# Every fourth token as a group, a third staging slot, values two groups ahead and early loads between stages, in a four-stage attention kernel

### What does this kernel compute?

```python
def enc(W1, b1, g, be, W2, b2):
    h = gelu(layernorm(x @ W1.T + b1, g, be))
    return (h @ W2.T + b2).reshape(Bsz, N, D)
sr = enc(er...); si = enc(ei...)
qr = heads(sr @ Wq_r.T + bq_r)        # likewise qi, kr, ki, vr, vi
ar = einsum('bhnd,bhmd->bhnm', qr, kr) + einsum('bhnd,bhmd->bhnm', qi, ki)
ai = einsum('bhnd,bhmd->bhnm', qi, kr) - einsum('bhnd,bhmd->bhnm', qr, ki)
w = softmax(sqrt(ar**2 + ai**2 + 1e-8) * HD**-0.5)
out_r = einsum('bhnm,bhmd->bhnd', w, vr); out_i = einsum('bhnm,bhmd->bhnd', w, vi)
attn_r = out_r @ Wo_r.T + bo_r; attn_i = out_i @ Wo_i.T + bo_i
R = einsum('bnd,ned->bne', attn_r, int_Wr) - einsum('bnd,ned->bne', attn_i, int_Wi)
I = einsum('bnd,ned->bne', attn_r, int_Wi) + einsum('bnd,ned->bne', attn_i, int_Wr)
# interference of the four (R, I), measurement, layer norm, and the tower:
y = relu(relu(concat([z, x]) @ W_top1 + b_top1) @ W_top2 + b_top2) @ W_top3
```

### What was edited?

- Groups: group g is now every fourth row-vector (index modulo 4) in place of 32 consecutive rows of each vector. The score products read a tile without a gap; ScalarE and VectorE read the result with a stride of four words and write it in group order. In the value stage the stationary operand is read from the tile with a stride of four words; `gather` and its buffer are gone, so two tiles are held there, and the weighted values are written with that stride.
- Staging: the output projections go through three slots (`AT_SLOTS`).
- Order in the value stage: value products run two groups ahead of the weighing, and the projection of a tile comes after two groups of the next.
- Between stages: the encoder's last two blocks do their first halves, then their second halves, and the first score tile is loaded when the first halves are done. The value weights are split inside the last score step, one of the two from a buffer `early`; the first value tile is loaded during the last scores, and the softmax of the last tile runs among the first value work. The first two interference weights are loaded into free space of `h` (`spare`) and split within the last tile's projections.

The diff is cut to the parts named above. VectorE reads and writes the score operands with the same strides as ScalarE; ScalarE and VectorE follow TensorE in the new order of groups. The softmax (in three parts) and its two ScalarE steps were moved out of the stage functions with the same operations, and semaphore counts follow the loads that no longer pass `raw`.

```diff
-            with pe.Fori(0, (16 - head) // 4) as i:
+            at_end = half == HALVES - 1 and job == "W2i"
+            with pe.Fori(0, (16 - head) // 4 - at_end) as i:
                 for k in range(4):
                     compute(i * 4 + (head + k), k, 4 if job == "W2i" else 0)
+            if at_end:
+                compute(12, 0, 4)
+                compute(13, 1, 4)
+                begin(14)
+                begin(15)
+                unit(14, 2, 4, 0)
+                unit(15, 3, 4, 0).then_inc(s.h_half_read, 1)
+                unit(14, 2, 4, 1).then_inc(s.block_done, 1)
+                unit(15, 3, 4, 1).then_inc(s.block_done, 1)
...
+def of_groups(ap):
+    return ap.rearrange("p (w g) -> p g w", g=GROUPS)
+def in_groups(ap):
+    return ap.rearrange("p (g w) -> p g w", g=GROUPS)
 def tile_view(m, buf):
-    return m.h[:, buf, :].rearrange("p (a b c w) -> p a b c w", a=2, b=2, c=C)
+    return m.h[:, :, bass.ts(buf, 4096)].rearrange("p a (b c w) -> p a b c w", b=2, c=C)
...
 def scores_sync(nc, sp, io, m, s):
     sp.wait_ge(s.stored, 32 * 32)
-    sp.wait_ge(s.block_done, HALVES * PER_HALF)
     for t in range(2):
+        if t == 0:
+            sp.wait_ge(s.h_half_read, 1)
+        else:
+            sp.wait_ge(s.block_done, HALVES * PER_HALF)
         load_tile(sp, m, io.s_scr, t, t, (s.r_tile_loaded[t], s.i_tile_loaded[t]))
     sp.wait_ge(s.stored, 32 * 32 * HALVES)
+    for k in range(2):
+        sp.dma_start(m.early[:, k, :], io.late_units[2 + k]).then_inc(s.early_loaded, 16)
     with sp.Fori(1, TILES // 2) as i:
...
-                mv = [view[:, mat % 2, part, c, :].rearrange("p (n g r) -> p g n r", n=N, g=GROUPS) for part in range(2)]
+                mv = [view[:, mat % 2, part, c, :] for part in range(2)]
...
         for mat, slot, name in MATRICES:
+            if isinstance(i, int) and 8 * i + k == STEPS_Q - 1 and mat >= 2:
+                cut(mat - 2)
             act.wait_ge(s.projected, i * 32 + (4 * k + mat + 1))
-            nc.scalar.activation(m.qk[:, buf, slot, 0, :], m.acc[:, mat, :], ACT.Identity,
+            nc.scalar.activation(in_groups(m.qk[:, buf, slot, 0, :]), of_groups(m.acc[:, mat, :]), ACT.Identity,
...
 def values_sync(nc, sp, io, m, s):
-    for index in range(4):
+    def tile(buf, t):
+        load_tile(sp, m, io.s_scr, buf, t, (s.v_tile_loaded[buf], s.v_tile_loaded[buf]))
+    load_matrix(sp, io, m, s, 0)
+    sp.wait_ge(s.projected, 4 * (STEPS_Q - PAIRS))
+    tile(0, 0)
+    for index in range(2, 4):
         load_matrix(sp, io, m, s, index)
-        if index == 0:
-            sp.wait_ge(s.projected, 4 * STEPS_Q)
-            load_tile(sp, m, io.s_scr, 0, 0, (s.v_tile_loaded, s.v_tile_loaded))
-    with sp.Fori(1, TILES) as t:
-        sp.wait_ge(s.gathered, t * 4)
-        load_tile(sp, m, io.s_scr, 0, t, (s.v_tile_loaded, s.v_tile_loaded))
+    sp.wait_ge(s.projected, 4 * STEPS_Q)
+    tile(1, 1)
+    with sp.Fori(1, TILES // 2) as i:
+        for buf in range(2):
+            sp.wait_ge(s.v_done, i * 16 + (8 * buf - 8))
+            tile(buf, i * 2 + buf)
 def values_tensor(nc, pe, io, m, s):
-    grouped = m.h[:, 1, :].rearrange("p (g a b c w) -> p g a b c w", g=GROUPS, a=2, b=2, c=C)
-    def value(t, g):
-        pe.wait_ge(s.gathered, t * 4 + (g + 1))
+    def value(i, buf, g):
+        t = i * 2 + buf
+        if g == 0:
+            pe.wait_ge(s.v_tile_loaded[buf], i * (16 * TILE_DMAS) + 16 * TILE_DMAS)
+        rows = tile_view(m, buf)
         for ri in range(2):
             if g or not isinstance(t, int) or t:
                 pe.wait_ge(s.v_lo, t * 8 + (2 * g + ri - 1))
             else:
                 pe.wait_ge(s.lo_done, 2 * (LATE_PAIR + ri + 1))
             for c in range(C):
-                st = [grouped[:, g, ri, part, c, :] for part in range(2)]
+                st = [of_groups(rows[:, ri, part, c, :])[:, g] for part in range(2)]
                 last = product(nc, m.stat[:, ri, :], st, matrix(m, ri, c, slice(0, D)), c == 0, c == C - 1)
...
-    pe.wait_ge(s.compacted, 4 * STEPS_Q)
-    value(0, 0)
+    pe.wait_ge(s.masked, 4 * STEPS_Q)
+    value(0, 0, 0)
     turn(0)
+    value(0, 0, 1)
...
-    def tile(t, _, more):
+    def tile(i, k, more):
+        t = i * 2 + k
         for g in range(GROUPS):
-            if g + 1 < GROUPS:
-                value(t, g + 1)
+            weigh(t, g)
+            if g + 2 < GROUPS:
+                value(i, k, g + 2)
             elif more:
-                value(t + 1, 0)
-                turn(t + 1)
-            weigh(t, g)
+                value(*following(i, k, 2), g + 2 - GROUPS)
+                if g + 2 == GROUPS:
+                    turn(t + 1)
         if isinstance(t, int) and t == 0:
             project_bias()
             pe.wait_ge(s.bo_done, 1)
         project(t, more)
...
+            if isinstance(t, int) and t == TILES - 1 and e < 4:
+                act.wait_ge(s.v_done, 8 * TILES)
+                act.wait_ge(s.first_loaded, 64)
+                mat, k = divmod(e, 2)
+                nc.scalar.copy(matrix_slot(m, mat, k)[0], first_unit(m, 4 + mat, k)).then_inc(s.hi_done, 1)
...
     part = slice(64 * hh, 64 * hh + 64)
-    out = [m.ot[part, ri, half, :, :].rearrange("p j (n r) -> p j n r", n=N)[:, :, :, 32 * g:32 * g + 32] for half in range(2)]
-    src = m.acc[part, 2 * ri:2 * ri + 2, :].rearrange("p b (j h n r) -> p (b j) h n r", j=2, h=2, n=N)[:, :, hh, :, :]
+    out = [m.ot[part, ri, half, :, :].rearrange("p j (w g) -> p j g w", g=GROUPS)[:, :, g, :] for half in range(2)]
+    src = m.acc[part, 2 * ri:2 * ri + 2, :].rearrange("p b (j h w) -> p (b j) h w", j=2, h=2)[:, :, hh, :]
     return out, src
...
+def stage_slot(m, e):
+    return m.raw[:, e % AT_SLOTS, :] if e % AT_SLOTS < 2 else m.at_more[:, :]
 def stage(m, e):
-    return m.raw[:, e % 2, 0:512], m.raw[:, e % 2, 512:1024]
+    return stage_slot(m, e)[:, 0:512], stage_slot(m, e)[:, 512:1024]
...
-            dve.wait_ge(s.v_done, t * 8 + (2 * g - 6))
-        nc.vector.tensor_copy(grouped[:, g], tiles[:, :, g, :].bitcast(F32)).then_inc(s.gathered, 1)
     def spread(t):
         if not isinstance(t, int) or t:
             dve.wait_ge(s.wt_done, t)
         w = m.weights[:, bass.ts(t, P)].rearrange("p (h m) -> p m h", m=N)
         nc.vector.tensor_tensor(m.spread[:, :, :].rearrange("p m (h n) -> p m h n", n=N),
...
             nc.vector.scalar_tensor_tensor(out=stage(m, e)[1].bitcast(F32R), in0=m.stat[:, 2 + e % 2, :],
                                            scalar=m.bo[:, e:e + 1], in1=stage(m, e)[0],
                                            op0=ALU.add, op1=ALU.subtract).then_inc(s.at_lo, 1)
+            if isinstance(t, int) and t == TILES - 1 and e < 4:
+                mat, k = divmod(e, 2)
+                dve.wait_ge(s.hi_done, (LATE_PAIR + 4 + mat) * 2 + (k + 1))
+                dst = matrix_slot(m, mat, k)
+                nc.vector.tensor_tensor(dst[1], first_unit(m, 4 + mat, k), dst[0].bitcast(F32), ALU.subtract).then_inc(s.lo_done, 1)
...
-    cut(0)
-    gather(0, 0)
-    cut(1)
+    dve.wait_ge(s.stored, 32 * 32 * HALVES)
     dve.wait_ge(s.scored, 4 * STEPS_Q)
-    dve.wait_ge(s.softmaxed, TILES)
     spread(0)
+    softmax(nc, dve, m, s, TILES - 1, 0)
     v_lo(0, 0)
+    softmax(nc, dve, m, s, TILES - 1, 1)
     wt_lo(0)
     expand(nc, nc.vector, dve, m, s, 0, 0, 0)
-    for g in range(1, GROUPS):
-        gather(0, g)
+    softmax(nc, dve, m, s, TILES - 1, 2)
...
     def tile(t, _, more):
         for g in range(GROUPS):
-            if g + 1 < GROUPS:
-                v_lo(t, g + 1)
-            elif more:
-                v_lo(t + 1, 0)
-            if g == 1 and more:
-                spread(t + 1)
-            if g >= 2 and more:
-                for other in (2 * g - 4, 2 * g - 3):
-                    gather(t + 1, other)
-            if g == 3 and more:
-                wt_lo(t + 1)
-            ot_lo(t, g)
             if g + 1 < GROUPS:
                 expand(nc, nc.vector, dve, m, s, t, g + 1, 0)
             elif more:
                 expand(nc, nc.vector, dve, m, s, t + 1, 0, 0)
+            ot_lo(t, g)
+            if g == 1 and more:
+                spread(t + 1)
+            if g + 2 < GROUPS:
+                v_lo(t, g + 2)
+            elif more:
+                v_lo(t + 1, g + 2 - GROUPS)
+                if g + 2 == GROUPS:
+                    wt_lo(t + 1)
...
+def first_unit(m, at, k):
+    return m.spare[:, 1, bass.ts(2 * (at - 4) + k, UNIT)]
...
-    sp.wait_ge(s.gathered, 4 * TILES)
-    for e in range(2):
-        sp.wait_ge(s.at_stored[e], 64 * 2)
+    sp.wait_ge(s.v_done, 8 * (TILES - 1))
+    for at in (4, 5):
+        for k in range(2):
+            sp.dma_start(first_unit(m, at, k), io.late_units[LATE_ORDER[at] * 2 + k]).then_inc(s.first_loaded, 16)
+    for slot in range(AT_SLOTS):
+        sp.wait_ge(s.at_stored[slot], 2 * 16 * AT_USES[slot])
     load_quarter(0)
+    sp.wait_ge(s.v_done, 8 * TILES)
     load_quarter(1)
-    for e in range(2):
```

(152 more changed lines are left out.)

33 lines of the change are left out of this document (15 added, 18 removed).

### What did one profiled run look like?

How to read it: one execution, slowest core, us unless ns; L and a number is a source line. 1 busy time by engine, 2 the same in 40 slices (tenths; PEclk the granted TensorE clock), 3 DMA queues, 4 the chain that set the end, 5 groups by cost and what they waited for, 6 DMA issues and landing times. The chain is left out here.

```text
span 3276.5 us, 38086 instructions
## 1 busy us (share of the span) xinstructions
PE 2988.9 (91%) x14288; PEld 2457.2 (75%) x14288; DVE 1646.8 (50%) x2042; ACT 1130.9 (35%) x1491; POOL 277.6 (8%) x339
## 2 busy tenths in 40 slices
PE   6999999999999999998999997998898799897366
PEld 4888888888888888886888885877677687775245
DVE  3337353432337343431566566454445219998843
ACT  3235223432325222531222222232233225665622
POOL 4000010010000001011000000222222100000000
PEclk9999999999999999998999998999999899998678
DMA  4323244454223344456132224435543466663100
GB/s 131 103 90 103 90 146 143 150 177 141 90 90 103 103 135 143 148 183 178 52 87 69 52 64 117 127 103 142 140 128 103 139 209 215 219 212 129 58 14 7
DMA packets 252052, 396.04 MB, mean 121 GB/s; under 512 B 16147, under 2 KB 180275, under 8 KB 251941
## 3 DMA queue, kind: packets, MB, share of 16 engines
q1 hardware_dynamic: 219792, 285.78, 28.7%
q0 software_dynamic: 31856, 108.58, 9.9%
q10 hardware_dynamic: 292, 0.16, 0.0%
HBM read 306.90 MB, written 87.56 MB: 120 GB/s over the span
## 5 line engine op out<-in xcount | busy, mean ns | idle before, releaser
L161 DVE TENSOR_TENSOR ws<-raw,ws 128x1024 fp32r<-128x1024 f32 x272 | 322.3, 1222 | 748.9 <-ACT ws L156 748.7
L156 ACT CAST ws<-raw 128x1024 fp32r<-128x1024 f32 x272 | 273.9, 1052 | 825.8 <-PE acc L391 772.2
L389 PE MATMUL acc<-x,ws 128*128 128x512 f32 x1152 | 450.1, 391 | 32.7 <-DVE ws L161 32.7
L390 PE MATMUL acc<-x,ws 128*128 128x512 f32 x1152 | 449.0, 390 | 0.0
L391 PE MATMUL acc<-x,ws 128*128 128x512 f32 x1152 | 448.9, 390 | 0.0
L389 PE MATMUL acc<-h,ws 128*128 128x512 f32 x1024 | 399.2, 390 | 0.0
L391 PE MATMUL acc<-h,ws 128*128 128x512 f32 x1024 | 398.4, 389 | 0.0
L390 PE MATMUL acc<-h,ws 128*128 128x512 f32 x1024 | 398.3, 389 | 0.0
L389 PE MATMUL acc<-h,x 128*128 128x512 f32 x656 | 270.4, 412 | 83.9 <-DVE h L1524 30.9
L389 PEld LDWEIGHTS acc<-x,ws 128*128 128x128 f32 x1152 | 216.8, 188 | 78.1 <-issue 33.2
L390 PE MATMUL acc<-h,x 128*128 128x512 f32 x656 | 265.1, 404 | 0.0
(11 more groups left out here) (202 smaller groups left out, 4961.5 us busy)
## 6 DMA issues: line engine op xcount, KB each, us to landing
raw<-in_w_units SPq DMA_DIRECT2D x272, 512.0 KB, 4.0
h<-s_scr SPq DMA_DIRECT2D x256, 256.0 KB, 5.1
s_scr<-tmp POOLq DMA_DIRECT2D x128, 256.0 KB, 4.1
a_scr<-raw POOLq DMA_DIRECT2D x64, 512.0 KB, 5.0
h<-a_scr SPq DMA_DIRECT2D x64, 512.0 KB, 6.3
raw<-in_late_units SPq DMA_DIRECT2D x57, 512.0 KB, 4.7
ri_scr<-stage POOLq DMA_DIRECT2D x32, 512.0 KB, 5.8
ri<-ri_scr POOLq DMA_DIRECT2D x16, 1024.0 KB, 8.3
```

What stands on the lines that cost most here:

```text
L156: nc.scalar.copy(dst[0], m.raw[:, k, :]).then_inc(s.hi_done, 1)
L161: nc.vector.tensor_tensor(dst[1], m.raw[:, k, :], dst[0].bitcast(F32), ALU.subtract).then_inc(s.lo_done, 1)
L389: nc.tensor.matmul(out, stationary[0], moving[0], start=start, stop=False)
L390: nc.tensor.matmul(out, stationary[0], moving[1], start=False, stop=False)
```

### What were the times without the change?

| | before |
|---|---|
| time, median of three runs (lowest to highest) | 3275.04 us (3271.05 to 3275.41) |
| the profiled execution: its own time / its span | 3278.15 us / 3276.5 us |
| mean granted TensorE clock | 0.961 |
| TensorE products, busy | 2988.9 us, 91% |
| VectorE / ScalarE / GpSimd, busy | 1646.8 us, 50% / 1130.9 us, 35% / 277.6 us, 8% |
| an encoder product of 512 columns, mean | 390 ns |
| moved by DMA | 396.04 MB, 121 GB/s |

### What was predicted before the run?

TensorE, busy for 91% of the span, was taken to bound the kernel. Terms of 54, 12, 20 and 18 us sum to 104, less 8 for new waits; predicted 3178 us, range 3150 to 3222.

### Faster or slower?

The edit saved 3.0% of the run time.

The changed kernel takes 3177.16 us, median of four runs (3174.34 to 3178.61), against 3275.22 us: ratio 0.9702, 95% interval 0.9686 to 0.9719. It is faster by 98 us.

The account below looks back on a forecast made before the run.

Parts of the forecast that it names:

- four places: TensorE's waits in the value stage and before the first score, value and interference products; 104 us in sum.
- The value stage, 54 us: Third slot and value groups computed ahead remove nearly all 34.7 and 9.3 us waits, plus part of the slow clock.
- Start of the score stage, 12 us: Before the first score product: tile load starts some 11 us earlier, against a 12.96 us wait; 12 us with the clock.
- Start of the value stage, 20 us: Before the first value product: 17.1 us wait for the regrouping copy goes; tile, weights and splits come early; 20 us.
- Start of the interference stage, 18 us: Before the interference stage: 18.2 us wait for split weights goes, as they are made in the last projection; 18 us.
- The 8 us for new waits: Deduction of 8 us for new waits; the projection waits again if the stride makes VectorE's 688 ns split much slower.
- The way to a slower kernel: 768 strided weight loads that can't hide, each delaying its product over 140 ns; slower had chance 0.06.

### Why was the prediction right?

The prediction was 3178 us, 97 us below the kernel before; measured were 3177.16. The main cause is the one it named: TensorE waited at four places, and the change takes the waits out, with the slow clock behind them. From the end of the encoder into the interference stage its waits fell from 103.5 to 23.0 us, and its busy time, for the same 14288 products, from 2988.9 to 2964.2 us. That the time was met within 1 us is partly luck. The terms, 104 us less 8 for new waits, make 96 us, against 98 between the medians and 104 between the two profiled executions. In these the tiles of the value stage gave 9 us more than forecast, the start of that stage 4 us less, and a gain of 9 us and a loss of 6.6 us that the forecast did not have nearly cancel.

**The value stage, 54 us forecast from 34.7 us of waits for a staging slot, 9.3 for the split of the weighted values and 10 of slow clock.** The seven tile intervals got 55.1 us shorter, like for like (the same number of value groups in both), the waits for a slot are gone and that for the split is 0.4 us ahead of the projections. The 55.1 us are net of what the stride costs in this stage, so they stand against 54 less 8, or 46 us: this term was too small. What the forecast had incomplete is the agent: it gave the slot waits to the third slot and the new order. With two slots in the changed kernel only 12.3 us of these waits come back, and the time is 20 us longer; with the next tile's load moved back under the projections as well they are 26.9 us, and another 25 us are lost. In the kernel before, 4 MB of tile load ran beside the projections' first stores, which then landed after 8.7 us in place of 4.9. So the third slot and the load's earlier place hold about equal shares of those waits, 12.3 and 14.6 us; the remaining 7.8 of the 34.7 us went with some other part of the change, and which one was not tried. The third slot alone in the kernel before gave 29 us and left 14.4 us of the waits. The order two groups ahead is worth 29 us when it alone is taken back (with one group ahead 3208 us): with one group ahead the projection waits 2.0 us per tile for a split that the stride made longer, 1089 in place of 688 ns, and runs at a granted clock of 0.93 behind it. These shares overlap and do not add up.

**Start of the score stage, 12 us.** It measured as forecast on its own: the waits went from 15.0 to 6.2 us, some 2 us of slow clock went with them, 11 us in all. The stage as a whole got 12.6 us shorter, with two things in it that the prediction did not have. The products of a score step no longer read their operand in runs of 32 words, 14.17 us per step in place of 14.47, which is 9 us in 31 intervals (put back, the step was 14.46). Against it one step, the 16th to the 17th, takes 20.8 us. Its timeline in the changed kernel (the last line is cut by the end of the view's window):

```profile
1764.34 3.14 PE L594 MATMUL stat<-qk 64*128 64x256 f32 x48
1771.13 0.79 PE L390 MATMUL acc<-h,x 128*128 128x512 f32 x1 [3.65 <-issue]
...
1785.14 2.06 PE L594 MATMUL stat<-qk 64*128 64x256 f32 x30
```

TensorE stands for 3.65 us with nothing in the profile to wait for, where its loop over the steps returns, and starts slow; it costs 6.6 us. That step took 19.3 to 21.9 us in the change and in all five kernels made from it, and 14.47 us in the kernel before and the one made from that. What holds TensorE there stays open; it was not tried apart. The traces give a lead. Blocks of 16 KB go over a queue that the profile calls "instruction": in the changed kernel three between 1764 and 1772 us, around the stop, and twelve more up to 1990 us; in the kernel before none between 1780 and 1900 us, where the same loop runs for the second time. So the loop's instructions may have to be loaded again there; no run shows that this is the cause.

**Start of the value stage, 20 us.** 15.6 us, like for like. The 17.1 us of waits for the regrouping copy are gone as forecast, but before the first value product TensorE still waits 2.73 us for the last scores to be masked, in the first tile the weighing waits 3.9 us for splits that VectorE makes among its softmax and weight splits, and the granted clock of this stretch rose only from 0.82 to 0.92.

**Start of the interference stage, 18 us.** 18.7 us up to its first product and 1.4 after it. With the early loads at the three transitions put back together, and the splits of the interference weights behind theirs, the time was 40 us longer, against 50 us forecast for the three, and the waits were 12.36, 10.04 and 17.95 us: the loads' issue points make most of these terms, in the last one together with the splits.

**The 8 us for new waits.** The stride costs about as much, but not as waits. The forecast held that strided weight loads would stay hidden behind the products. They nearly do: they take 310 in place of 188 to 193 ns and delay each value product by 11 ns, 1.07 us per tile; with the access patterns put back the value stage was 8.7 us shorter. The projection does not wait again, as was feared of the longer splits, since two value groups cover them. New waits came elsewhere: the weighing waits 7.6 us in the first and last tile (7.4 with the access patterns put back, so the stride is not their cause; before, other waits of 3.9 and 3.4 us stood in these two tiles), and TensorE stops once in the score stage, as told above. The way to a slower kernel, a delay of 140 ns per value product, was off by more than ten times; by the prediction's own numbers, 97 us over 768 loads, 126 ns would have been enough.

### What carries over to other kernels?

When an engine waits for a buffer that a store must free, look at what else the DMA engines move just then: here a load issued at a better point took as much out of the wait as a third buffer (14.6 and 12.3 us). Price a wait with the slow clock that follows it: waits of 2 us per tile, with the slow clock that followed, made most of 29 us. A stage's first load belongs behind the last read of the space it needs, not behind the end of the stage before; half a buffer freed early was worth 9 us of waiting.

### What did the runs show of the hardware?

- A stride of four words (16 bytes) costs by where it lies. Splits that write it to SBUF (VectorE's also read it there) went from 582 to 1092 ns on ScalarE and from 688 to 1089 on VectorE; weight loads from 193 to 310 ns. Reading PSUM with the same stride and writing SBUF densely cost nothing: the score splits took 687 and 748 ns before and after. The Trainium skill, Advanced Engine Details and Errata, section SBUF Cachelines, gives lines of 16 bytes and a penalty when each access falls on another line; the SBUF rows agree.
- A moving operand in runs of 32 words costs about 6 ns per product of 512 columns in the score stage: products 233 ns apart, 227 without gaps.
- VectorE and GpSimd do not share the expansion of the weights in time. Started together, one ran at its own length and the other stood until it was done. The change, 2100 to 2400 us, durations ns least/median/most:

```profile
L1072 POOL TENSOR_TENSOR wf<-wt,own_row x21: 1917/1919/2958, 2104.9 to 2393.8; 128x1024 fp32r<-128x1024 f32 x21
L1072 DVE TENSOR_TENSOR wf<-wt,own_row x21: 1224/2971/2976, 2104.9 to 2393.8; 128x1024 fp32r<-128x1024 f32 x21
```

Either VectorE takes its 1224 ns and GpSimd 2958, or GpSimd 1919 and VectorE 2971. With one group ahead, where VectorE starts later, all were 1225 and 1919. The Trainium skill, SBUF — State Buffer, section Terms, calls the port pair of the two an exclusive lock that the loser waits for in full; these rows agree. In the change the wait hides behind value products.
